# LayerNorm's normalizing step on ScalarE instead of VectorE, and a router mask built with two operations fewer

**Trace summary.** The page is one execution under the profiler, slowest core; times in us unless marked ns, Lnnn a source line. Parts: engine busy times, 40 slices in busy tenths (PEclk is TensorE's granted clock), DMA queues, the critical chain, the costliest instruction groups (busy, mean ns, idle before and its releaser), DMA issues.

```text
span 997.4 us, 22252 instructions
## 1 busy us (share of the span) xinstructions
PE 950.3 (95%) x7840; PEld 934.4 (94%) x7840; DVE 874.8 (88%) x2388; ACT 404.3 (41%) x1102; POOL 520.3 (52%) x702
## 2 busy tenths in 40 slices
PE   5588999999999999999999999999999999999897
PEld 3577999999999999999999999999999999999886
DVE  2488899999999999999999999999999999999883
ACT  2434344334344443434444343444444344443231
POOL 4056555455456555545654554565455456545540
PEclk9899999999999999999999999999999999999999
DMA  6410100111110011111001111100111110000000
GB/s 157 150 54 27 28 13 26 38 38 38 37 36 10 26 36 36 36 36 36 12 24 36 36 36 36 36 15 22 36 36 36 36 36 18 19 11 11 11 23 22
DMA packets 42050, 35.24 MB, mean 35 GB/s; under 512 B 12936, under 2 KB 41760, under 8 KB 42016
## 3 DMA queue, kind: packets, MB, share of 16 engines
q1 hardware_dynamic: 42016, 34.79, 11.3%
HBM read 26.39 MB, written 8.39 MB: 35 GB/s over the span
## 4 chain that ended last, share of the span: by engine, by line
PE 87%; DVE 7%; SPq 2%; DMA 1%; issue 1%; POOL 1%; ACT 0%; POOLq 0%; DVEq 0%; ACTq 0%
PE pH L724 17%; PE pH L742 17%; PE pV L495 9%; PE pA L495 8%; PE pB L495 7%; PE pC L495 5%; PE pD L495 4%; PE pH L727 3%; PE pE L495 2%; PE pB L614 2%; PE pB L618 2%; PE pB L578 1%; PE pD L578 1%; PE pC L578 1%; PE pE L578 1%; SPq L292 1%
## 5 line engine op out<-in xcount | busy, mean ns | idle before, releaser
L424 POOL TENSOR_TENSOR ve<-mv,eps_xattn 128x2 f32<-128x2 f32 x96 | 19.2, 200 | 287.1 <-DVE mv L979 287.1
L426 POOL TENSOR_TENSOR rstd<-ve,half 128x2 f32<-128x2 f32 x192 | 144.7, 754 | 15.0
L975 DVE BATCH_NORM_STATS2 st<-work 128x6 f32<-128x256 f32 x384 | 144.6, 418 | 6.6
L724 PE MATMUL pH<-x2T_hi,w_hi 128*128 128x256 f32 x512 | 149.0, 291 | 0.9 <-DVE work L1155 0.9
L742 PE MATMUL pH<-w_hi,hid_hi 128*128 128x256 f32 x512 | 147.0, 287 | 0.0
L742 PE MATMUL pH<-w_lo,hid_hi 128*128 128x256 f32 x512 | 144.4, 282 | 0.0
L742 PE MATMUL pH<-w_hi,hid_lo 128*128 128x256 f32 x512 | 144.3, 282 | 0.0
L724 PE MATMUL pH<-x2T_lo,w_hi 128*128 128x256 f32 x512 | 143.1, 280 | 0.0
L724 PE MATMUL pH<-x2T_hi,w_lo 128*128 128x256 f32 x512 | 142.9, 279 | 0.0
L986 DVE TENSOR_SCALAR work<-work,mv,rstd 128x256 f32<-128x256 f32 x256 | 122.3, 519 | 3.3 <-POOL rstd L426 2.3
L897 ACT ACTIVATE hid_hi<-pH 128x512 fp32r<-128x512 f32 x128 | 76.3, 596 | 109.8 <-PE pH L727 109.8
(11 more groups left out here) (212 smaller groups left out, 2970.1 us busy)
## 6 DMA issues: line engine op xcount, KB each, us to landing
x_sb<-in_x SPq DMA_DIRECT2D x32, 256.0 KB, 2.7
xT_sb<-in_xT SPq DMA_DIRECT2D x32, 256.0 KB, 2.9
out<-work SPq DMA_DIRECT2D x32, 256.0 KB, 2.2
ctx_sb<-in_ctxT SPq DMA_DIRECT2D x32, 120.0 KB, 3.0
work<-in_w1T SPq DMA_DIRECT2D x1, 1024.0 KB, 11.9
work<-in_w2T SPq DMA_DIRECT2D x1, 1024.0 KB, 14.4
work<-in_basisT SPq DMA_DIRECT2D x1, 256.0 KB, 3.9
work<-in_WqT SPq DMA_DIRECT2D x1, 256.0 KB, 5.0
```

The source lines that it names most:

```text
L426: pool.tensor_tensor(rstd[k][:, :], ve[k][:, :], half[:, :], ALU.pow).then_inc(s_rstd[k], 1)
L724: pe.matmul(pH[f % 2][:, cols(n, S)], lhs, rhs, start=(m == 0), stop=False)
L975: t = dve.bn_stats(st[k][:, c, :], src[:, c, :])
```

**Timings so far.**

| what | value |
|---|---|
| time, median of 3 | 996.49 us (995.76 to 996.51) |
| the profiled execution: time, span | 999.11 us, 997.4 us |
| TensorE matmuls busy | 950.3 us (95%) |
| VectorE busy | 874.8 us (88%) |
| GpSimd busy | 520.3 us (52%) |
| ScalarE busy | 404.3 us (41%) |
| TensorE busy in 0 to 50, 50 to 100, 100 to 150 us | 27.0, 41.1, 48.2 us |
| TensorE busy in 900 to 950 us | 45.4 us |
| `normed` on VectorE (256 operations on a `work` tile) | 122.3 us, 519 ns each |

**Computes.**

```python
def ln(x, eps):                      # (x - mean) / sqrt(var + eps), over the last axis
    ...
x = ln(x + linear_attention(x), 1e-5)                            # LayerNorm 1
h = gamma * ln(attention(x, x, x, causal) + x, 1e-3) + beta      # 2
h = gamma * ln(attention(h, context, context) + h, 1e-3) + beta  # 3
f = relu(h @ W1 + b1)
o = relu(gamma * ln(f + h, 1e-3) + beta)                         # 4
x = ln(x + o, 1e-5)                                              # 5
prob = softmax(x @ router_w.T + router_b)
mask = top_4_of_16(prob)                                         # one flag for each block of 64 units
hid = relu(where(mask, x @ w1.T + b1, 0))
x = ln(x + hid @ w2.T + b2, 1e-5)                                # 6
```

**Patch.** The six steps `ln1` to `ln6` move from VectorE's turn to ScalarE's, two of them (`ln2`, `ln4`) counted with a lag one higher. VectorE computed (x - mean) * rstd with one operation for each tile; ScalarE computes x * rstd + shift, with shift = -(mean * rstd) made by GpSimd in two more operations. VectorE's writes of the summed tiles now wait for ScalarE's read of the sequence before. In the mask, `match_replace` reads the four largest values in place out of a wider tile `top` and writes straight into the tile that is transposed. `struck` then holds -2 for a kept block and the positive exponential for another; ScalarE makes Relu(value + 1) of it, which is 0 for a kept block and at least 1 for another, and `expand` holds -1e30 in place of 1.

```diff
     "scalar": [
-        ("x1t", 1), ("ctx", 1), ("lg", 4), ("zt", 2), ("qkv", 0), ("mt", 4), ("g", 1), ("cs", 2),
-        ("cx", 0), ("cpt", 2), ("h0", 4), ("ret", 0), ("s", 1), ("v", 1), ("h1", 4), ("pt", 1),
-        ("h2", 4), ("z3t", 2), ("x2t", 3), ("h3", 4),
+        ("ln2", 2), ("x1t", 1), ("ctx", 1), ("lg", 4), ("ln4", 3), ("zt", 2), ("qkv", 0), ("mt", 4),
+        ("g", 1), ("cs", 2), ("cx", 0), ("cpt", 2), ("h0", 4), ("ln6", 5), ("ln5", 3), ("ret", 0), ("s", 1),
+        ("v", 1), ("h1", 4), ("pt", 1), ("ln3", 2), ("h2", 4), ("z3t", 2), ("x2t", 3), ("h3", 4), ("ln1", 0),
     ],
     "vector": [
-        ("sc", 0), ("h0", 4), ("s", 1), ("cpv", 2), ("ret", 0), ("ln5", 3), ("v", 1), ("ln3", 2),
-        ("pt", 1), ("h1", 4), ("out1", 0), ("h2", 4), ("z3t", 2), ("ln6", 5), ("pv", 1), ("h3", 4),
-        ("x2t", 3), ("ln1", 0), ("w1", 2), ("x1t", 0), ("ln2", 1), ("lg", 3), ("ln4", 2), ("tk", 3),
+        ("sc", 0), ("h0", 4), ("s", 1), ("cpv", 2), ("ret", 0), ("v", 1),
+        ("pt", 1), ("h1", 4), ("out1", 0), ("h2", 4), ("z3t", 2), ("pv", 1), ("h3", 4),
+        ("x2t", 3), ("w1", 2), ("x1t", 0), ("lg", 3), ("tk", 3),
         ("ctx", 0), ("y1", 4), ("cs", 1), ("g", 0), ("x2sum", 2), ("cpt", 1),
     ],
...
-            pool.memset(ex.bitcast(F32), 1.0).then_inc(made["expand"], 1)
+            pool.memset(ex.bitcast(F32), -BIG).then_inc(made["expand"], 1)
...
             def norm_scale(k, b, eps):
...
                 pool.tensor_tensor(rstd[k][:, :], ve[k][:, :], half[:, :], ALU.pow).then_inc(s_rstd[k], 1)
+                after(pool, s_rstd[k], b + 1)
+                pool.tensor_tensor(scaled[k][:, :], mv[k][:, :, 0], rstd[k][:, :], ALU.mult).then_inc(s_scaled[k], 1)
+                after(pool, s_scaled[k], b + 1)
+                pool.tensor_tensor(shift[k][:, :], scaled[k][:, :], minus[:, :], ALU.mult).then_inc(s_shift[k], 1)
...
             def mt(b, par):
                 after(act, s_hmm[3], b - 1)
-                copy(maskT[par][:, :], pE[:, 0:S], s["mt_mm"], b + 1, s["maskT"])
+                after(act, s["mt_mm"], b + 1)
+                act.activation(maskT[par][:, :], pE[:, 0:S], ACT.Relu, bias=1.0).then_inc(s["maskT"], 1)
...
+            def normed(k, dst, src, b):
+
+                after(act, s_shift[k], b + 1)
+                for c in range(TC):
+                    a = act.activation(dst[:, c, :], src[:, c, :], ACT.Identity, scale=rstd[k][:, c:c + 1],
+                                       bias=shift[k][:, c:c + 1])
+                a.then_inc(s_ln[k], 1)
...
+            def ln2(b, par):
+
+                after(act, s["zt_mm"], b)
+                after(act, s["h"], b)
+                normed(2, z2, asum, b)
...
-            def normed(k, dst, src, b):
-
-                after(dve, s_rstd[k], b + 1)
-                for c in range(TC):
-                    t = dve.tensor_scalar(dst[:, c, :], src[:, c, :], mv[k][:, c, 0:1], rstd[k][:, c:c + 1],
-                                          ALU.subtract, ALU.mult)
-                t.then_inc(s_ln[k], 1)
...
             def out1(b, par):
                 dve.wait_ge(s_x[par], loads(b, par))
                 after(dve, s["out1_mm"], b + 1)
+                after(dve, s_ln[1], b)
                 dve.tensor_tensor(flat(x1p), pA[:, :], flat(x_sb[par]), ALU.add).then_inc(s["x1p"], 1)
...
                 for c in range(TC):
-                    t = dve.max(top8[:, c, :], prob[:, c, 0:NBLK])
-                t.then_inc(s["top8"], 1)
-                after(dve, s["top8"], b + 1)
-
-                dve.tensor_copy(top4[:, :, 0:TOPK], top8[:, :, 0:TOPK]).then_inc(s["top4"], 1)
-                after_apart(dve, s["top4"], b + 1, own)
-                for c in range(TC):
-                    t = dve.match_replace(struck[:, c, :], top4[:, c, :], prob[:, c, :], -2.0)
+                    t = dve.max(top[:, c, 0:8], prob[:, c, 0:NBLK])
+                t.then_inc(s["top"], 1)
+                after_apart(dve, s["top"], b + 1, own)
+
+                for c in range(TC):
+                    t = dve.match_replace(struck[:, c, 0:NE],
+                                          top[:, c, :].rearrange("p (a b) -> p a b", a=2)[:, :, 0:TOPK],
+                                          prob[:, c, :], -2.0)
                 t.then_inc(s["struck"], 1)
-                after(dve, s["struck"], b + 1)
-                dve.tensor_scalar(nmask[:, :, 0:NBLK], struck[:, :, 0:NBLK], -1.5, -BIG, ALU.is_gt, ALU.mult)\
-                    .then_inc(s["nmask"], 1)
```

More of the change, by code:

```diff
@@ L107, in decoder_kernel @@
         g_col, be_col = sb("g_col", [P, KC]), sb("be_col", [P, KC])
-        NX = NBLK + 2
         expand = sb("expand", [P, FC, P], F32R)
@@ L194, in decoder_kernel @@
         prob = sb("prob", [P, TC, NE])
[L195 to L198, removed]
+        top = sb("top", [P, TC, 16])
+        struck = sb("struck", [P, TC, P])
         maskT = [sb(f"maskT{i}", [P, S], F32R) for i in range(2)]
@@ L208, in decoder_kernel @@
         rstd = {k: sb(f"rstd{k}", [P, TC]) for k in LN}
+        scaled = {k: sb(f"scaled{k}", [P, TC]) for k in LN}
+        shift = {k: sb(f"shift{k}", [P, TC]) for k in LN}
+        minus = sb("minus", [P, TC])
         loaded = {n: sem(f"loaded_{n}") for n in
@@ L231, in decoder_kernel @@
             "cpt_mm prcT prcTl rsumc cpv_mm csum h2g h2 x1c z3t_mm z3h z3l w1_mm fpre fsum z4g z4b x2p x2b "
-            "x2t_mm x2Th x2Tl lg_mm logit lmax prob top8 top4 struck nmask mt_mm maskT y_mm ysum").split()
+            "x2t_mm x2Th x2Tl lg_mm logit lmax prob top struck mt_mm maskT y_mm ysum").split()
         s = {n: sem(f"s_{n}") for n in names}
@@ L240, in decoder_kernel @@
         s_rstd = {k: sem(f"s_rstd{k}") for k in LN}
+        s_scaled = {k: sem(f"s_scaled{k}") for k in LN}
+        s_shift = {k: sem(f"s_shift{k}") for k in LN}
         s_ln = {k: sem(f"s_ln{k}") for k in LN}
@@ L332, in first_loads @@
                 for n in range(2):
-                    sp.dma_start(expand[NBLK + n:NBLK + n + 1, :, :].bitcast(F32),
+                    sp.dma_start(expand[NE + n:NE + n + 1, :, :].bitcast(F32),
                                  b1_parts[:, n, :].bitcast(F32)).then_inc(made["bias_rows"], 16)
@@ L348, in _ @@
             first_loads()
-            lag = dict(TURN["vector"])["ln6"]
+            lag = dict(TURN["scalar"])["ln6"]
             def turn(i, par):
@@ L390, in _ @@
             pool.memset(half[:, :], -0.5).then_inc(made["fills"], 1)
+            pool.memset(minus[:, :], -1.0).then_inc(made["ident"], 1)
             pool.memset(eps_block[:, :], EPS_BLOCK).then_inc(made["fills"], 1)
@@ L398, in _ @@
             pool.memset(causal_r[:, :].bitcast(F32), 0.0).then_inc(made["ident"], 1)
-            pool.wait_ge(made["ident"], 3)
+            pool.wait_ge(made["ident"], 4)
             pool.affine_select(out=causal_r[:, :], in_=causal_r[:, :].bitcast(F32), compare_op=ALU.is_ge, fill=-BIG,
@@ L413, in _ @@
                                pattern=[[-P, FC], [-1, P]], channel_multiplier=BLK).then_inc(made["expand"], 1)
-            pool.memset(nmask[:, :, :], 0.0).then_inc(made["fills"], 1)
+            pool.memset(struck[:, :, :], 0.0).then_inc(made["fills"], 1)
             pool.memset(prob[:, :, :], -1.0).then_inc(made["fills"], 1)
-            pool.memset(top4[:, :, :], -1.0).then_inc(made["fills"], 1)
-            pool.wait_ge(made["fills"], 7)
-            pool.memset(nmask[:, :, NBLK:NX], 1.0).then_inc(made["fills"], 1)
+            pool.memset(top[:, :, :], -1.0).then_inc(made["fills"], 1)
             own = made["fills"]
@@ L581, in x1t @@
             def x1t(b, par):
-                ready(pe, b, ("ident", 5))
+                ready(pe, b, ("ident", 6))
                 after(pe, s_ln[1], b + 1)
@@ L697, in mt @@
             def mt(b, par):
-                ready(pe, b, ("fills", 10))
-                after(pe, s["nmask"], b + 1)
+                ready(pe, b, ("fills", 9))
+                after(pe, s["struck"], b + 1)
                 for c in range(TC):
-                    mm = pe.transpose(pE[:, cols(c)], nmask[:, c, :], ident[:, :])
+                    mm = pe.transpose(pE[:, cols(c)], struck[:, c, :], ident[:, :])
                 mm.then_inc(s["mt_mm"], 1)
@@ L899, in hidden, with ln1, ln3, ln4 @@
                 return step
+            def normed(k, dst, src, b):
[4 more added lines that the diff above has]
+                a.then_inc(s_ln[k], 1)
+            def ln1(b, par):
+                after(act, s["x1c"], b - 1)
+                after(act, s["asum"], b - 1)
+                normed(1, x1[par], x1p, b)
+            def ln2(b, par):
+                after(act, s["zt_mm"], b)
+                after(act, s["h"], b)
+                normed(2, z2, asum, b)
+            def ln3(b, par):
+                after(act, s["z3t_mm"], b)
+                after(act, s["h2"], b)
+                normed(3, z3, csum, b)
+            def ln4(b, par):
+                after(act, s["z4b"], b)
+                normed(4, z4, fsum, b)
```

(22 more changed lines are left out.)

**Outcome.** The edit cost 0.85% of the run time.

| | before | after |
|---|---|---|
| time, median of 4 | 996.5 us (995.8 to 997.0) | 1006.4 us (1004.5 to 1006.8) |
| ratio to before, 95% interval | | 1.0085 [1.0073, 1.0097] |
| span of the profiled execution | 997.4 us | 1004.5 us |
| TensorE, VectorE, ScalarE, GpSimd busy | 950, 875, 404, 520 us | 957, 686, 596, 593 us |

What follows compares the result with a forecast made beforehand. The prediction took TensorE to bound the kernel wherever its pipeline is full, leaving only fill and drain to gain. It summed 5 + 2 - 2.7, about 4 us off 996.5, to 992.3 us, range 988.5 to 997.0.

Steps and rivals of the forecast that it cites:

- The bound of the full turns: From 200 to 850 us TensorE is busy for all 650 us, so freeing VectorE can't shorten that stretch.
- The strongest rival that was named: In 30 or so full turns TensorE misses operands by 0.3 us each: 9 us added, 1001.5 us; slower had chance 0.14.
- The mask's term: Where the pipeline fills and drains, dropping the mask's copy and compare takes back about 5 us of TensorE's four waits.
- 2 us from relieving VectorE: In the drain, VectorE's additions and remainders start earlier; with six or so waits for normalized tiles this might give 2 us.
- 2.5 to 3 us for the longer LayerNorm: About 0.7 us more latency per LayerNorm, some four on the draining chain, returns 2.5 to 3 us.
- ScalarE's order: In full turns, a LayerNorm waiting for its shift holds up roundings behind it in in-order ScalarE; the rival's 9 us.

**Why the prediction was wrong.**

**Main cause.** The kernel became slower (996.5 to 1006.4 us) because LayerNorm's move cost more where the pipeline fills and drains than the new mask gained: each LayerNorm's way to its normalized tile is longer, by two tiny GpSimd operations above all, and the move let another operation slide forward to where it blocks one of GpSimd's. The new mask without LayerNorm's move took 993.2 us, so the move costs the other 13.2 us. The starts of the transposition of x1, once a turn, show where: of 13.0 us between the spans of these two kernels 9.0 lie in the fill, up to sequence 4, 4.0 in the drain and none in the full turns. 6.8 us came back when the two GpSimd operations, and with them the subtraction of the mean, were left out of every LayerNorm (1002.6 to 995.8 us), and 3.8 us when one subtraction of weight preparation was put back in its old place (1006.4 to 1002.6 us). The last 2.6 us weren't isolated; the spans put 2.2 us of difference in the drain, where ScalarE's pair of activations (1.09 us for VectorE's 0.7 to 1.0) and its strict order remain as candidates. The kernel before measured 996.5 beside one set of runs and 997.8 to 997.9 beside the others, so each of these shares is good to about 1 us.

**The bound of the full turns: right.** From 200 to 850 us TensorE is busy for 650 of 650 us before and after, although VectorE's busy time there falls from 605 to 471 us. The strongest rival that was named, 0.3 us missed in each full turn, didn't happen. The full turn did grow from 29.05 to 29.11 us, 1.6 us in all. It does so with the new mask alone as well, so LayerNorm isn't the reason; why is open.

**The mask's term: right in size.** It was put at about 5 us for four waits of 6.3 us. With the mask alone TensorE's wait for it fell to 0.2 us and the kernel took 0.9944 [0.9927, 0.9962] of the time before, 4.5 us less in the medians and 5.9 in the spans. Most of the gain lies in the drain: from the last transposition of x1 to the end it took 83.8 us with the mask alone and 89.0 before. With the whole change it took 87.8, so LayerNorm gave 4.0 of the 5.2 us back there. The sum counted the waits only; in the kernel before, TensorE also ran at half clock for 3.4 us of the drain, and with the mask alone it didn't, so the agreement in size may be luck in part.

**2 us from relieving VectorE: wrong.** The step took TensorE's waits for normalized tiles as waits for VectorE's queue. They became waits for ScalarE and weren't shorter: 9.4 us in 9 waits after the change, against 6.6 us in 8 before. With the two GpSimd operations left out and the subtraction put back they did shrink, to 3.9 us in 5, but TensorE then waited 7.0 us for tiles that ScalarE rounds or whose remainders VectorE takes behind it (x1T, hT, prcT_lo), against 2.2 us with the mask alone, and that kernel was still 2.6 us slower than the one with the mask alone. The 189 us taken from VectorE bought nothing.

**2.5 to 3 us for the longer LayerNorm: the step that failed.** Its unit was nearly right: 0.7 us of latency were assumed for each LayerNorm, and 0.55 us for the two operations and up to 0.4 for the longer activations were measured. The count was wrong. It laid four LayerNorms on the draining chain and none on the filling one, so it put the fill at nothing, although the table of before showed TensorE idle for 10.7 us between 50 and 150 us. LayerNorm's move cost 9.0 us in the fill and 4.0 in the drain. Without the two operations the transposition of x1 of sequence 4 started at 121.8 us instead of 127.2: 5.4 us in the fill, and only 2.0 in the drain.

**What the sum left out: the place of another operation.** In the diff, the remainder of w2, one subtraction on 128x2048 elements, slid forward to right behind the statistics of LayerNorm 2, because the step between them moved away. It ran from 52.29 us for 2.26 us, and GpSimd's `ve` on 128x2 elements, the next step of the LayerNorm on TensorE's chain, took 2.15 us instead of 0.20 beside it. With the subtraction behind the next remainder of x1T, `ve` took 0.20 us. The Trainium skill says of this, on the page SBUF — State Buffer, section "Who interferes with whom", that a VectorE instruction with two inputs in SBUF contends with a GpSimd instruction that reads SBUF; the trace agrees, with 2.15 us against 0.20.

**What the sum left out: the clock.** In the 8 us from 50 us on, TensorE was busy for only 4.65 us, and from 58.0 to 64.8 us its clock was granted at 0.5, 1.2 instead of 2.4 GHz. Twelve matmuls took 2.93 us. With 27 matmuls without use in its idle time TensorE was busy for 7.59 us of the same 8, the clock stayed at 2.4 GHz there, the twelve took 1.64 us, and the transposition of x1 of sequence 2 started 2.0 us earlier. Behind the next gap the clock of that kernel fell after all, for 3.4 us from 70 us on, and 1.2 us were left at the end of the span. The Trainium skill describes the two levels and ties the lower one to an idle array (TensorE: Matmul & The Clock Gate, section "What's actually happening"); this trace agrees, with 4.65 us busy of 8 ahead of the fall and 7.59 where there was none. So a wait in the fill can be paid twice, once as idle time and again as matmuls at half clock. Without the shift operations no half-clock stretch is left between 40 and 990 us, where two of 3.4 us stood with them, so part of their 6.8 us may be this second price; how much wasn't measured.

**ScalarE's order** was named as the danger, but in the full turns. The change's order stays clear of it there, yet not by far: with LayerNorm 6 and 5 moved behind four more steps the kernel took 1041.2 us, as the full turn grew to 30.50 us. In the fill the order of two steps did cost something: with the rounding of x1T put ahead of LayerNorm 2 the transposition of sequence 4 came 4.1 us earlier, but the full turns and the drain gave 3.3 us back, and the kernel took 1005.7 us.

**What to carry to other kernels.**

Where TensorE is busy without a break, moving work off a busy engine gains nothing there, and the fill and the drain decide: count what the move adds to one item's chain in both, hand-overs and tiny operations included (0.55 us here, six times for each sequence, were worth 6.8 us). After moving a step, look at what now stands beside its neighbours: an operation that slides forward can block another engine's small one. Take a mask or any tail that gets shorter by itself; here that half of the change took 0.6% off, while the whole added 0.85%.

**What the runs showed of the hardware.**

- A VectorE subtraction of two SBUF tiles (128x2048, 2.26 us) held up a GpSimd operation on 128x2 elements that began 0.17 us after it, for nearly all of its time: 2.15 us against 0.20.
- Idle gaps of TensorE in the fill were paid again in this kernel: after 4.65 us busy of 8, 6.8 us at half clock. Useless matmuls in the gaps kept the clock up there and brought 2.0 us at sequence 2, but a stretch of 3.4 us at half clock came behind the next gap, and the span was 1.2 us shorter.
- A pair of ScalarE activations on 128x256 with scale and bias from SBUF takes 1.09 us.
